# First table's stores between the loads, targets in four pieces, sums cleared in four pieces

**Trace summary.** One profiled execution on the slowest core, in us unless ns is written; L12 is line 12 of the kernel. 1 busy time (PEld: TensorE's weight loads), 2 busy tenths in 40 slices (PEclk: granted clock), 3 DMA queues, 4 the chain that ended last, 5 costly groups with the idle time before them and its releaser, 6 DMA issues.

```text
span 6584.7 us, 114777 instructions
## 1 busy us (share of the span) xinstructions
PE 4323.0 (66%) x26255; PEld 3329.1 (51%) x26255; DVE 4213.2 (64%) x11349; ACT 3527.8 (54%) x9392; POOL 4736.0 (72%) x4997
## 2 busy tenths in 40 slices
PE   4677667666776777775665656666656666656665
PEld 4555555555555555554454544444445445445444
DVE  5777777777777777773566335655655655655647
ACT  2455555545555555554565246656656556556655
POOL 2777777777777777777775477777777777777773
PEclk6555555556555555555576555765765765765766
DMA  3222222222222222223231232232232232232222
GB/s 99 62 59 60 58 58 59 59 58 58 61 58 58 58 60 58 58 59 64 50 63 47 54 63 51 63 67 50 62 68 50 61 68 50 63 68 50 62 48 89
DMA packets 347004, 397.26 MB, mean 60 GB/s; under 512 B 194214, under 2 KB 256339, under 8 KB 345464
## 3 DMA queue, kind: packets, MB, share of 16 engines
q0 software_dynamic: 156000, 247.42, 20.0%
q1 hardware_dynamic: 190496, 144.47, 7.8%
HBM read 330.66 MB, written 62.43 MB: 60 GB/s over the span
## 4 chain that ended last, share of the span: by engine, by line
POOL 70%; issue 23%; DVE 3%; PE 3%; SPq 1%; DMA 1%; POOLq 0%; ACT 0%; DVEq 0%; ACTq 0%
POOL big L742 69%; PE bank L1091 1%; DVE big L1824 1%; DVE z_col L1817 1%; PE bank L1340 0%; PE bank L1156 0%; DVE big L1842 0%; SPq L478 0%; DMA table<-room 0%; DVE big L1958 0%; DVE big L1963 0%; SPq L491 0%; PE bank L1214 0%; DMA arena<-table 0%; DVE z_col L1816 0%
## 5 line engine op out<-in xcount | busy, mean ns | idle before, releaser
L742 POOL DMA_INDIRECT big<-table,c_idx x4875 | 4609.8, 946 | 1670.5 <-issue 1485.1
L848 ACT ACTIVATE side<-bank 64x512 bf16<-64x512 f32 (+1 forms) x1365 | 736.2, 539 | 1732.7 <-PE bank L1121 1597.3
L1156 PE MATMUL bank<-room,big 128*98 128x64 f32 x9750 | 1582.7, 337 | 1.1
L1156 PEld LDWEIGHTS bank<-room,big 128*98 128x98 f32 x9750 | 1484.2, 250 | 16.8
L836 ACT ACTIVATE big<-big,c_w 128x97 f32<-128x97 f32 x4875 | 1392.3, 364 | 0.1
L1121 PE MATMUL bank<-ident,room 128*64 128x128 f32 x4875 | 1198.0, 389 | 141.1 <-ACT side L848 76.0
L1527 DVE TENSOR_TENSOR arena<-bank,arena 125x500 f32 x979 | 663.4, 678 | 370.1 <-PE bank L1182 96.7
L1121 PEld LDWEIGHTS bank<-ident,room 128*64 128x64 f32 x4875 | 690.9, 158 | 335.1 <-issue 188.2
L1182 PE MATMUL bank<-arena 128*125 128x250 bf16 x1958 | 556.3, 402 | 432.6 <-DVE arena L1527 296.5
L1241 PE MATMUL bank<-ident,c_v 128*25 128x128 f32 x195 | 79.8, 409 | 1021.0 <-DVE c_v L1652 1021.0
L1650 DVE TENSOR_REDUCE c_own<-bank 128x50 f32<-128x150 f32 x195 | 61.1, 313 | 917.2 <-DMA big<-table,c_idx 887.2
(11 more groups left out here) (261 smaller groups left out, 5476.5 us busy)
## 6 DMA issues: line engine op xcount, KB each, us to landing
big<-table,c_idx POOLq DMA_INDIRECT x4875
counts_d<-arena SPq DMA_DIRECT2D x89, 488.3 KB
big<-table SPq DMA_DIRECT2D x150, 193.4 KB
arena<-counts_d SPq DMA_DIRECT2D x6, 3125.0 KB
a_win<-table SPq DMA_DIRECT2D x975, 0.5 KB
table<-room SPq DMA_DIRECT2D x50, 193.4 KB
arena<-table SPq DMA_DIRECT2D x50, 193.4 KB
t_int<-dst_pad SPq DMA_DIRECT2D x576, 12.5 KB
```

What stands on the lines that cost most here:

```text
L742: pool.indirect_dma_start(rows[:, r, t, :], None, table, bass.IndirectOffsetOnAxis(ap=c_idx[:, r, t:t + 1], axis=0)).then_inc(ring["gather ...
L848: act.activation(onehot_t[0:W, k % TURN_BUFS, 0:n * P], psX[0:W, 0:n * P], ACT.Copy).then_inc(s["onehot_copied"], 1)
L1156: last = pe.matmul(bank_sum[PAIR[r]][0:SUMS, k * W:(k + 1) * W], rows[:, r, t, 0:SUMS], onehot[:, r, t, :], start=(t % GT == 0), stop=(t % ...
```

**Starting point.**

| What | Value |
|---|---|
| Device time, median of 3 runs | 6588.2 us (6586.61 to 6591.1) |
| Profiled execution: own time, span | 6586.46 us, 6584.7 us |
| Busy: GpSimd, TensorE, VectorE, ScalarE | 72%, 66%, 64%, 54% |
| Chain that ended last: GpSimd L742 | 69% |
| First gather (L742) starts | 131.97 us |
| First and last copy of a table window (L811) start | 30.17 us, 119.84 us |
| From one window's projection (L1091) to the next's, 103 to 116 us | 2.60 us |
| Clear of `acc` (L730), from 6.62 us | 10.57 us |
| VectorE's small L1872, from 13.65 us; the next four times | 3.57 us; 0.17 to 0.18 us |

**Task.**

```python
h = jnp.maximum(_layernorm(x), 0.0)                 # x: (12500, 96)
def _gat_conv(x, src, dst, W, a_src, a_dst, b, n_nodes):
    h = x @ W.T
    e = _leaky((h @ a_src)[src] + (h @ a_dst)[dst], 0.2)
    m = segment_max(e, dst)
    ex = jnp.exp(e - m[dst])
    alpha = ex / segment_sum(ex, dst)[dst]
    return segment_sum(h[src] * alpha[:, None], dst) + b
def _graph_norm(x, weight, bias, mean_scale):
    xc = x - mean_scale * jnp.mean(x, axis=0)
    return weight * xc * rsqrt(jnp.mean(xc * xc, axis=0) + 1e-5) + bias
h1 = _leaky(_graph_norm(_gat_conv(h, ..., W1, ...)), 0.01)
out = x + _leaky(_graph_norm(_gat_conv(h1, ..., W2, ...)) + h, 0.01)
```

**Patch.** The strided loads (now `load_ends`) and the target list (now `load_targets`, a quarter at a time) move behind the first stores of the first table: `load_ends` after the store of window 6, the quarters after those of windows 8, 10, 12 and 14. The loop of the first table's stores is unrolled for that. The first clear of `acc` becomes four memsets, the third and fourth of which wait for VectorE's windows 5 and 15. In `finish` of both layers the four matmuls of the mean wait for the sum of u alone, and only the four of the squares for the last sum of squares.

```diff
-            by_tile = ...   (t_first, t_last, first_i, last_i: four strided loads)
+            def load_ends():
+                ... the four strided loads, and the two of row_next ...
+            def load_targets(q):
+                sp.dma_start(row_v[0:NCH, q * CE // 4:(q + 1) * CE // 4].bitcast(I32), dst.rearrange("(c e) -> c e", e=CE)[:, q * CE // 4:(q + 1) * CE // 4]).then_inc(s["check_in"], 16)
             sp.wait_ge(s["consts_made"], 1)
-            sp.dma_start(row_v[0:NCH, :].bitcast(I32), dst.rearrange("(c e) -> c e", e=CE)).then_inc(s["check_in"], 16)
-            ... the two loads of row_next ...
             sp.dma_start(table[N:N + W, :], zeros[0:W, 0:ROW]).then_inc(s["pad_written"], 16)
...
-                over(sp, NW, turn)
+                if l == 1:
+                    over(sp, NW, turn)
+                    return
+                for w in range(NW):
+                    turn(w // RING, w % RING)
+                    if w == 6:
+                        load_ends()
+                    if w in (8, 10, 12, 14):
+                        load_targets((w - 8) // 2)
...
-            pool.memset(acc[:, :], 0.0).then_inc(s["acc_clear"], 1)
+            quarter = (N + W) // 4
+            for q in range(4):
+                if q > 1:
+                    pool.wait_ge(s["xn_ready"], X_LOAD * (2 * q - 3) + 1)
+                last = pool.memset(acc[:, q * quarter:(q + 1) * quarter], 0.0)
+            last.then_inc(s["acc_clear"], 1)
...
-                    made.start(pool.tensor_tensor(sums_w[0:BLOCK, 0, :, :], sums_w[0:BLOCK, 0, :, :], u_of(w), ALU.add))
+                    summing = pool.tensor_tensor(sums_w[0:BLOCK, 0, :, :], sums_w[0:BLOCK, 0, :, :], u_of(w), ALU.add)
+                    if w < NW - 1:
+                        made.start(summing)
+                    else:
+                        summing.then_inc(s["summed_u"], 1)
...
-                pe.wait_ge(s["added_up"], (l + 1) * NW)
                 for z, bank in enumerate((psE, psU)):
+                    pe.wait_ge(s["summed_u"] if z == 0 else s["added_up"], (l + 1) * (1 if z == 0 else NW))
...
-            dve.wait_ge(s["check_in"], 48)
+            dve.wait_ge(s["check_in"], 16 * 6)
```

More of the change, by code:

```diff
@@ L295, in gat_kernel @@
         xn_ready xt_done y_ready projected tab_copied
-        sums_turned self_weight z_made weighed u_made shifted squared added_up shift_sum stat_sum gn_var gn_std gn_ready
+        sums_turned self_weight z_made weighed u_made shifted squared added_up summed_u shift_sum stat_sum gn_var gn_std gn_ready
         hres_made hro_made v_made v_active out_ready
@@ L493, in _ @@
                 load_x(k, big[:, x_loads[k][0] * BXW:])
[L495 to L499, removed]
@@ L500, in _ @@
-            sp.dma_start(last_i[0:1, :], by_group[GT * P - 1:GT * P, :], allow_slow_non_contiguous=True).then_inc(s["firsts_in"], 16)
+            def load_ends():
+                by_tile = dst[0:BUILT].rearrange("(t a) -> a t", a=P)
+                sp.dma_start(t_first[0:1, 0:NT], by_tile[0:1, :], allow_slow_non_contiguous=True).then_inc(s["tiles_in"], 16)
+                sp.dma_start(t_last[0:1, 0:NT], by_tile[P - 1:P, :], allow_slow_non_contiguous=True).then_inc(s["tiles_in"], 16)
+                by_group = dst.rearrange("(g a) -> a g", a=GT * P)
+                sp.dma_start(first_i[0:1, :], by_group[0:1, :], allow_slow_non_contiguous=True).then_inc(s["firsts_in"], 16)
+                sp.dma_start(last_i[0:1, :], by_group[GT * P - 1:GT * P, :], allow_slow_non_contiguous=True).then_inc(s["firsts_in"], 16)
+                sp.dma_start(row_next[0:NCH - 1, 0:1].bitcast(I32), dst[CE:E].rearrange("(c e) -> c e", e=CE)[:, 0:1],
+                             allow_slow_non_contiguous=True).then_inc(s["check_in"], 16)
+                sp.dma_start(row_next[NCH - 1:NCH, 0:1].bitcast(I32), dst[E - 1:E].rearrange("(p a) -> p a", p=1)).then_inc(s["check_in"], 16)
@@ L501, in _ @@
+            def load_targets(q):
+                sp.dma_start(row_v[0:NCH, q * CE // 4:(q + 1) * CE // 4].bitcast(I32), dst.rearrange("(c e) -> c e", e=CE)[:, q * CE // 4:(q + 1) * CE // 4]).then_inc(s["check_in"], 16)
             sp.wait_ge(s["consts_made"], 1)
-            sp.dma_start(row_v[0:NCH, :].bitcast(I32), dst.rearrange("(c e) -> c e", e=CE)).then_inc(s["check_in"], 16)
-            sp.dma_start(row_next[0:NCH - 1, 0:1].bitcast(I32), dst[CE:E].rearrange("(c e) -> c e", e=CE)[:, 0:1],
-                         allow_slow_non_contiguous=True).then_inc(s["check_in"], 16)
@@ L505, in _ @@
-            sp.dma_start(row_next[NCH - 1:NCH, 0:1].bitcast(I32), dst[E - 1:E].rearrange("(p a) -> p a", p=1)).then_inc(s["check_in"], 16)
             sp.dma_start(table[N:N + W, :], zeros[0:W, 0:ROW]).then_inc(s["pad_written"], 16)
```

**Estimate beforehand.** Until the first gather, making the first table was taken as the bound, through ScalarE's 31.8 us wait for store 0; GpSimd carries the chain afterwards. The sum was 6588.2 - 22 + 7 - 2 = about 6571 us, range 6562 to 6580.

**Effect.** The edit hardly moved the run time (-0.24%).

| What | Before | After |
|---|---|---|
| Device time, median of 12 runs each | 6590.01 us (6586.61 to 6591.82) | 6574.67 us (6569.36 to 6575.32) |
| Ratio, 95% interval | | 0.9976 (0.9968 to 0.9984) |
| Profiled execution: own time, span | 6586.46, 6584.7 us | 6571.45, 6569.6 us |
| ScalarE's copy of window 4 starts (waits for store 0) | 72.67 us | 49.96 us |
| ScalarE waited for stores in the first table | 32.6 us, 2 times | 37.0 us, 15 times |

The account below looks back on a forecast made before the run.

Parts of the forecast that it names:

- The restart 22 us earlier: First table: store 0 issued at about 33 us, landing near 50 us, so the table's pipeline restarts about 22 us earlier.
- The 7 us given back: First table's stores: strided loads among them cost some 3 us at window 11, the four target quarters another 4 us.
- The total: Whole kernel: about 6571 us, with the first table ending about 15 us earlier and the norms saving 2 us.
- The norms, 2 us: Both graph norms: half of the 3.67 us of sums runs under GpSimd's last addition, saving 1 us each.
- The split clear, nothing: Start of the kernel: it frees VectorE of some 3 us early, but that is spent waiting for store 0.
- The other side: Stores 6 to 7: strided loads cost 20 us again, quarters delay stores; about 6588 us; chances 0.25 within 0.2%, 0.03 slower.

**Why the prediction was right, and which term was off.**

**The main cause.** The kernel is 15.3 us faster because SyncE issues the first table's stores right behind x, and no longer behind 3,208 single words and 1.6 MB of targets. ScalarE's copy of window 4, which waits for the first store, starts at 49.96 us instead of 72.67, the table ends at 108.0 us instead of 119.8, and the first gather comes at 120.7 us instead of 132.0. With the new order alone, and neither the split clear nor the earlier matmuls, the kernel was 11.6 us faster, and its first gather came at 120.2 us; with those two alone it was 2.1 us faster, which can't be told from nothing by the times.

**The restart 22 us earlier: right.** The forecast was that the store of window 0 lands near 50 us, as 5.1 MB at 118 GB/s lie ahead of it; the copy of window 4, which waits for it, started at 49.96 us. The detail that the store would be issued at 33 us was wrong: the row of zeros before it, 0.58 us in the kernel before, was held for 8.17 us by a queue full of x, and the store was issued at 40.45 us. No cost of it shows: the store landed when the forecast said, since the data of x were ahead of it either way.

**The 7 us given back: too small, and the term that was off.** The forecast was that the words and the targets, now among the stores, give back 7 us of the 22. Measured were 22.7 - 11.8 = 10.9 us. From the copy of window 4 to that of window 11 the kernel before took 16.9 us and the changed one 22.3: the words gave back 5.4 us, where the forecast had some 3. From there to the last copy it was 30.3 us before and 35.8 after: the quarters of the targets gave back 5.5 us, where it had 4.

For the four strided loads the forecast had an issue time of about 12 us, from 2.16 us for 625 words (which comes to 11.1). They took 7.2 us, and the two loads of `row_next`, which move with them and which it left out, 3.9 us, so the 11.4 us in all are near its 12 by chance. The copy of window 11 waited 5.25 us all the same: in 60 to 64 us only 1 GB/s flowed, and the store of window 7 was issued only at 66.67 us, behind them.

For the quarters the forecast had 12 us of transfer (1.6 MB at its own 118 GB/s are 13.6) and a cost of 4 us without a working. What it left out is that the stores need the same transfer time: a store (0.2 MB, 1.7 us) and half a quarter (1.7 us) take 3.3 us at 120 GB/s, more than the 2.6 us of a window, so no slack was left to repay what the words had cost. The copies of windows 13, 15, 17 and 19 waited 3.9, 3.8, 1.3 and 3.3 us, the transfers ran at 117 to 120 GB/s from 72 to 108 us, and TensorE stood still for 6.8 of these 36 us.

**The total: partly luck.** The start was worth 11.3 us at the first gather and not the 15 of the forecast; everything behind it was worth 4.0 us by the medians and not 2. The two misses pull in opposite directions, so 15.3 us lies nearer to the 17 forecast than the start alone does.

**What was behind the 120 GB/s.** It is not the queue. With the quarters issued by ScalarE, from a queue of its own, the flow stayed at or under 129 GB/s in every slice of 3 us and the first gather came within 0.1 us of the changed kernel's. It is not the number of transfers either: the list as one transfer flowed at 120 GB/s in the kernel before, and as four among the stores at 117 to 120. It is the number of rows. With the same quarters split into 120 and 5 rows instead of 125, the flow between 72 and 88 us rose from 120 to 162 GB/s, the DMA engines' share from 0.33 to 0.51, the first gather came 6.4 us earlier, and the kernel was 22.6 us faster than before the change instead of 15.3. Once the quarters were through, in the same execution, the stores, still of 125 rows, flowed at 113 GB/s and a share of 0.34 (84 to 100 us). No run split the stores too. A share of 0.30 to 0.34 at 117 to 120 GB/s is about 5 of 16 engines (0.31). The Trainium skill, page DMA: Bandwidth & Descriptors, section Why a DMA increments its semaphore by 16 and not by 1, says that a transfer from these queues runs on the largest number of engines up to 16 that divides its rows, and always on the lowest-numbered ones: 5 for 125 rows and 15 for 120. The traces agree with it in the share, 0.33 for 125 rows and more for 120; which engines ran they do not show. The same page, section Issuing engines are not separate DMA queues, says that transfers end up on the same 16 DMA engines and interleave there, whichever engine starts them, which the run with ScalarE bears out.

**Which transfers mattered.** With the words alone put ahead of the stores again the first gather came only 1.6 us later than with the full change; with the targets alone ahead again it came 4.6 us later. The medians agree: those two kernels were 13.4 and 10.3 us faster than before the change, the full one 15.3. Counted from the kernel before, with the two behind the stores one at a time, moving the targets is worth 9.7 us at the first gather (131.97 to 122.28), moving the words 6.7 us (to 125.30), both 11.3 us. The gains don't add, since the second one runs into the transfers' own bound.

**The norms, 2 us: right in cause, but with two effects that the forecast did not have.** The forecast was that half of each norm's sums runs under GpSimd's last addition. The four matmuls of the mean now do, which saves 0.95 us in each norm. The second norm gained a further 2.5 us in its window loop: from the first to the last sum of u took 61.3 us before and with the new order alone, and 58.8 us in all kernels that had the earlier matmuls. Halfway through, the windows change from a pace of 2.58 to one of 2.30 us, in which VectorE's small operation L1840 takes 0.61 us instead of 0.90 and GpSimd's sum L804 1.38 instead of 1.00. Part of that is lost again behind: from the start of the second norm's sums to the end of the span took 68.1 us before and 69.4 after (67.4 with the new order alone, 68.9 to 70.1 in the other kernels with the earlier matmuls). The edit touches only the last window, so how it brings either about stays open; no run was made on it.

**The split clear, nothing: right.** VectorE got its 3.4 us back at 13.6 us and spent them in the wait for store 0. With the clear and the norms' edit alone the copy of window 4 was no earlier than before (73.0 us).

**The other side.** Slower or equal would have needed the strided loads to cost their full 20 us again between the stores. The forecast held that unlikely, as the first two of them had run against full queues; they took 7.2 us to issue, and 20 us before.

**What to carry to other kernels.**

A transfer that nobody needs soon should stand behind the first store that an engine waits for. How much of the gain stays depends on the room that compute leaves the transfers (here 11.8 of 22.7 us stayed by the end of the table): before moving it, compare what one step of the loop then takes to transfer, its bytes over the measured flow, with the step's compute time, and count what is still waiting in the queue. When the flow is steady at a fraction of the DMA engines' share (here 120 GB/s at 0.33), look at the row count of the transfers before their order; 120 + 5 rows instead of 125 were worth more than half of this whole reordering (6.4 against 11.3 us at the first gather). The issue time of a transfer behind a full queue says little of the transfer: the first strided load took 8.19 us there and 0.94 us with a few stores ahead of it.

**What the runs showed of the hardware.**

- Loads and stores of 125 rows, with more of them waiting, flowed at 113 to 134 GB/s over stretches of 9 to 20 us (the most for the target list alone, 60 to 69 us in the kernel before), with 0.30 to 0.34 of the time of the 16 DMA engines busy, from one queue or two, at granted clocks of 0.50 and 1.00. Loads of 120 rows among these stores brought single slices of 3 us to 174 to 196 GB/s.
- 3,208 single words of 4 bytes, and the 125 of `row_next`, held the flow at 1 to 4 GB/s for 9 us (60 to 69 us), at a share of 0.64 in the first four. Ahead of the stores they delayed the first by 11.0 us.
- A memset on GpSimd held up a small operation on VectorE: L1872 took 3.57 us from 13.65 us, and ended at 17.22 us, just after the clear of `acc` (17.19 us); with the clear split, its first half ending at 12.00 us, the same operation took 0.17 us. Not every operation is held up: the reduction L1871 took 2.15 us beside the memset and 2.15 us later without it. The Trainium skill, page SBUF — State Buffer, section SBUF: two separate sides, describes a pair of ports that GpSimd shares with some of VectorE's instructions, and which the engine that starts first holds for its whole instruction; the trace agrees.
